# Reordering the mix stage, loading its weights in the first routing, and expert weights ahead of tokens

## The edit

- Mix weights and mask tables (`lev`, `diag`) live for the whole program. Routing a loads the weights behind its own inputs and makes the masks and the centred Wv on VectorE behind its last group; the two index tables are made among the constants. The mix no longer loads, makes or waits for them, and all four of its first inputs are loaded at once.
- In a step of the mix, VectorE assigns slots behind the factors of level 3 and the fifth take, where it did so ahead of both.
- In a step of the mix, GpSimd adds the mixed terms 8 and 9 ahead of the first two token columns' scatters, where it did so behind them.
- At the start of an expert stage, the sync queue issues two weight pieces ahead of the first token block, and half of that block's transfers (k = 1) are issued by ScalarE's queue.

```diff
--- before.py
+++ after.py
+            c(pool.iota(S.mix.rc[:, 0, :], pattern=[[0, N]], base=0, channel_multiplier=1))
+            c(pool.iota(S.mix.rc[:, 1, :], pattern=[[1, N]], base=0, channel_multiplier=0))
...
+                for dst, src in S.mix.loads:
+                    sp.dma_start(dst, src).then_inc(weights_loaded, 16)
...
+                def masks():
+                    s_i, t_i = S.mix.rc[:, 0, :], S.mix.rc[:, 1, :]
+                    for l in range(6):
+                        c(dve.tensor_scalar(bits[:, 0], s_i, l + 1, (N >> (l + 1)) - 1,
...
+                def centre_wv():
+                    dve.wait_ge(weights_loaded, 16 * len(S.mix.loads))
+                    by_head = S.mix.square[2][:, :, :].rearrange("p c (h n) -> p (c h) n", n=N)
+                    c(dve.tensor_reduce(wv_mean[:, :], by_head, AX.X, ALU.add))
...
                         assign(s)
                     if s + 4 < NG:
                         statistics(s + 4)
+                masks()
+                centre_wv()
...
-                def load(i, u, b):
+                def load(i, u, b, ks=range(DC)):
...
-                        for k in range(DC):
+                        for k in ks:
                             cs = slice(k * P + j * BLK, k * P + j * BLK + BLK)
...
-                load(0, 0, 0)
                 for k in range(2):
                     weights(0, 0, k)
+                load(0, 0, 0, (0,))
                 load_tails(0, 0)
...
+                for j in range(QUADS):
+                    cs = slice(P + j * BLK, P + j * BLK + BLK)
+                    act.dma_start(xq[0][j * BLK:(j + 1) * BLK, 1, :].rearrange("i (n d) -> i n d", d=BLK),
+                                  x_d[0][:, 0:FULL // BLK, cs]).then_inc(xq_loaded[0], 16)
                 for k in range(4):
                     weights_high(0, 0, k)
                 loop_with_ends(act, E // 2, step)
...
-                for g in range(3):
+                for g in range(4):
                     load(g)
-                for dst, src in loads:
-                    sp.dma_start(dst, src).then_inc(weights_loaded, 16)
-                load(3)
                 for j in range(PAIRS):
                     S.empty_rows(sp, "b", j)
...
-                    if s == -2:
-                        masks()
-                        centre_wv()
...
                     if live(F):
                         clamp(F, 1)
+                    factors(L, 3)
+                    keep(L, 4)
                     if live(Z):
                         assign(Z)
-                    factors(L, 3)
-                    keep(L, 4)
                     if live(F):
                         for m in range(8, 10):
...
                 for s in STEPS:
-                    if s == -1:
-                        pool.wait_ge(weights_loaded, 16 * len(loads))
...
                         scale_gates(K)
-                    if live(Z):
-                        scatter(Z, (0, 1))
                     if live(F):
                         for m in range(8, 10):
                             mix_add(F, m)
+                    if live(Z):
+                        scatter(Z, (0, 1))
                     if live(K):
                         gate(K)
                         root_spread(K)
...
-                    if s == -1:
-                        act.wait_ge(weights_loaded, 16 * len(loads))
...
                     pe.wait_ge(mixed, g * 10 + mixes[2])
-                    if g == 0:
-                        pe.wait_ge(wv_centred, 1)
...
-                    if s == -2:
-                        pe.wait_ge(weights_loaded, 16 * len(loads))
...
+class MixTables:
...
+        self.lev = sb("lev", [P, 6, N], mybir.dt.int32)
+        self.diag = sb("diag", [P, N], mybir.dt.int32)
+        self.rc = sb("rc", [P, 2, N], mybir.dt.int32)
+        self.ch = sb("ch", [P, 8, DC])
+        self.maa_w1 = sb("maa_w1", [P, DC, P + N])
+        self.maa_w2 = sb("maa_w2", [P, D])
+        self.maa_w2r = sb("maa_w2r", [N, D])
+        self.square = [sb(n, [P, DC, D]) for n in ("Wr", "Wk", "Wv", "Wo")]
...
+        self.loads = [(self.ch[:, :, :], ch_d)]
+        for j, f in enumerate(self.STRIPS + [self.REST, self.REST]):
+            self.loads.append((strip(self.maa_w1, j), strip(maa_w1_d, f)))
...
+        with ExitStack() as mix_ctx:
+            S.mix = MixTables(nc, mix_ctx, mix_weights)
```

More of the change, by code:

```diff
@@ L184, in route @@
         prefix_used = sem("prefix_used")
+        weights_loaded = sem("weights_loaded")
+        bits = sb("bits", [P, 4, N], mybir.dt.int32)
+        hits = sb("hits", [P, 2, N])
+        wv_mean = sb("wv_mean", [P, DC * H])
         dif_ready = sem("dif_ready")
@@ L217, in _ @@
                 c = Chain(dve, chain)
+                def masks():
+                    s_i, t_i = S.mix.rc[:, 0, :], S.mix.rc[:, 1, :]
+                    for l in range(6):
+                        c(dve.tensor_scalar(bits[:, 0], s_i, l + 1, (N >> (l + 1)) - 1,
+                                            ALU.logical_shift_right, ALU.bitwise_and))
+                        c(dve.tensor_scalar(bits[:, 1], t_i, l + 1, None, ALU.logical_shift_right))
+                        c(dve.tensor_scalar(bits[:, 2], s_i, l, 1, ALU.logical_shift_right, ALU.bitwise_and))
+                        c(dve.tensor_scalar(bits[:, 3], t_i, l, 1, ALU.logical_shift_right, ALU.bitwise_and))
+                        c.settle()
+                        c(dve.tensor_tensor(hits[:, 0], bits[:, 0], bits[:, 1], ALU.is_equal))
+                        c(dve.tensor_tensor(hits[:, 1], bits[:, 3], bits[:, 2], ALU.is_gt))
+                        c.settle()
+                        c(dve.tensor_tensor(S.mix.lev[:, l, :], hits[:, 0], hits[:, 1], ALU.mult))
+                        c.settle()
+                    c(dve.tensor_scalar(bits[:, 0], s_i, N - 1, None, ALU.bitwise_and))
+                    c.settle()
+                    c(dve.tensor_tensor(S.mix.diag[:, :], bits[:, 0], t_i, ALU.is_equal))
+                    c.settle()
+                def centre_wv():
+                    dve.wait_ge(weights_loaded, 16 * len(S.mix.loads))
+                    by_head = S.mix.square[2][:, :, :].rearrange("p c (h n) -> p (c h) n", n=N)
+                    c(dve.tensor_reduce(wv_mean[:, :], by_head, AX.X, ALU.add))
+                    c.settle()
+                    c(dve.tensor_scalar(wv_mean[:, :], wv_mean[:, :], 1.0 / N, None, ALU.mult))
+                    c.settle()
+                    c(dve.tensor_tensor(by_head, by_head, wv_mean[:, :].unsqueeze(2).to_broadcast([P, DC * H, N]),
+                                        ALU.subtract))
+                    c.settle()
                 def statistics(g):
@@ L952, in mix_and_route @@
         ex = [sb(f"ex{u}", [P, GQ]) for u in range(2)]
[L954 to L969, removed]
+        M = S.mix
+        lev, diag, ch, maa_w1, maa_w2, maa_w2r, gw1, dw1, dgw2, ln_g, ln_b = (
+            M.lev, M.diag, M.ch, M.maa_w1, M.maa_w2, M.maa_w2r, M.gw1, M.dw1, M.dgw2, M.ln_g, M.ln_b)
+        Wr, Wk, Wv, Wo = M.square
+        STRIPS, REST = M.STRIPS, M.REST
         PP = ctx.enter_context(nc.psum_tensor("m_PP", [P, 2, GT], F32))
@@ L974, in mix_and_route @@
         B = [ctx.enter_context(nc.psum_tensor(f"m_B{k}", [P, GT], F32)) for k in range(NBK)]
[L976 to L989, removed]
         x_loaded = [sem(f"x_loaded{u}") for u in range(XIN)]
         x_stored = [sem(f"x_stored{u}") for u in range(XOUT)]
[L993 to L996, removed]
         cleared = sem("cleared")
@@ L1147, in norm_in @@
                     moments(xin[g % XIN], st, mv, mv_ready)
[L1149 to L1175, removed]
                 def differences(g):
@@ L1210, in take @@
                         if g == 0:
-                            dve.wait_ge(masks_made, 1)
                             dve.wait_ge(cleared, 1)
@@ L1528, in scatter @@
                                 oob_is_err=False).then_inc(scattered[w], 16)
-                pool.iota(s_i, pattern=[[0, N]], base=0, channel_multiplier=1).then_inc(iotas, 1)
-                pool.iota(t_i, pattern=[[1, N]], base=0, channel_multiplier=0).then_inc(iotas, 1)
                 pool.memset(minus_half[:, :], -0.5)
@@ L2022, in _, with __init__, sb @@
                         output(K, 1)
+class MixTables:
+    STRIPS = [0, 4, 1, 2]
+    REST = 3
+    def __init__(self, nc, ctx, sources):
+        def sb(name, shape, dt=F32):
+            return ctx.enter_context(nc.sbuf_tensor(f"m_{name}", shape, dt))
+        self.lev = sb("lev", [P, 6, N], mybir.dt.int32)
[6 more added lines that the diff above has]
+        self.square = [sb(n, [P, DC, D]) for n in ("Wr", "Wk", "Wv", "Wo")]
+        self.gw1 = sb("gw1", [P, DC, N])
+        self.dw1 = sb("dw1", [P, DC, N])
+        self.dgw2 = sb("dgw2", [P, D])
+        self.ln_g = sb("ln_g", [P, D])
+        self.ln_b = sb("ln_b", [P, D])
+        ch_d, maa_w1_d, maa_w2_d, square, gw1_d, gw2_d, dw1_d, dw2_d, ln_g_d, ln_b_d = sources
```

(25 more changed lines are left out.)

## The program it belongs to

```python
def ffn(x):                                   # x is layer-normed
    vals, idx = top_k(x @ router_w.T + router_b, 2)
    pos = position of each choice within its expert; kept = pos < 1280
    packed[e, pos] = x                        # rows scattered into slots
    h = gelu(packed @ w1[e] + b1[e]);  eo = h @ w2[e] + b2[e]
    return sum over the 2 choices of gate * eo
def mix(x):                                   # x is layer-normed
    xx = shift(x) - x
    lora = tanh((x + xx * maa_x) @ maa_w1)    # 5 strips of 32
    xw, xk, xv, xr, xg = x + xx * (maa_f + lora_f @ maa_w2_f)
    r, k, v = xr @ Wr, xk @ Wk, xv @ Wv
    g = tanh(xg @ gate_w1) @ gate_w2
    w = exp(-exp(time_decay + tanh(xw @ decay_w1) @ decay_w2))
    for t: y_t = r_t @ (S + u * k_t v_t);  S = w_t * S + k_t v_t
    return (normalise(y) * ln_g + ln_b) * g @ Wo
x = x + 0.5 * ffn(ln(x));  x = x + mix(ln(x));  x = x + 0.5 * ffn(ln(x))
```

## Baseline

| | |
|---|---|
| median of 3 runs | 3132.58 us |
| the profiled execution, its time | 3135.91 us |
| its span | 3134.2 us |
| PE busy | 2798.0 us (89%) |
| DVE busy | 2007.3 us (64%) |
| ACT busy | 1569.3 us (50%) |
| POOL busy | 1263.8 us (40%) |
| mean granted TensorE clock | 0.959 of full speed |
| scatters of the mix (L1525), 128 | 152.9 us busy |
| mixing adds on POOL (L1472), 160 | 181.3 us busy |

### Profiler output for the unedited kernel

One profiled execution on the slowest core, in us unless ns is written; L12 is line 12 of the kernel. 1 busy time (PEld: TensorE's weight loads), 2 busy tenths in 40 slices (PEclk: granted clock), 3 DMA queues, 4 the chain that ended last, 5 costly groups with the idle time before them and its releaser, 6 DMA issues. The chain is left out here.

```text
span 3134.2 us, 63544 instructions
## 1 busy us (share of the span) xinstructions
PE 2798.0 (89%) x22016; PEld 2270.3 (72%) x22016; DVE 2007.3 (64%) x4585; ACT 1569.3 (50%) x2717; POOL 1263.8 (40%) x1072
## 2 busy tenths in 40 slices
PE   6627999999999986899998999974899999999997
PEld 6626888888888872567666666663788888888886
DVE  5525666666666644678888888753666666666664
ACT  5514666566556542344444444321556655656653
POOL 2671223233222233456767677644123322223233
PEclk9999999999999996999999999965999999999999
DMA  9825554445455429011111111001544545545444
GB/s 340 302 82 115 97 85 82 86 86 94 78 89 89 73 28 324 2 29 36 40 39 42 43 36 49 29 33 48 118 87 87 94 77 89 89 86 87 79 74 148
DMA packets 540965, 281.28 MB, mean 90 GB/s; under 512 B 397591, under 2 KB 503131, under 8 KB 540480
## 3 DMA queue, kind: packets, MB, share of 16 engines
q1 hardware_dynamic: 482848, 203.20, 26.1%
q0 software_dynamic: 57888, 75.16, 14.0%
HBM read 150.83 MB, written 146.41 MB: 95 GB/s over the span
## 5 line engine op out<-in xcount | busy, mean ns | idle before, releaser
L719 POOL DMA_INDIRECT acc_a<-ae_ob,ae_to x160 | 259.8, 1624 | 679.7 <-ACT ae_ob L672 614.2
L719 POOL DMA_INDIRECT acc_b<-be_ob,be_to x150 | 242.9, 1620 | 641.1 <-ACT be_ob L672 589.7
L690 ACT ACTIVATE be_h<-be_pH,b 128x512 f32<-128x512 f32 (+1 forms) x384 | 236.8, 617 | 357.8 <-PE be_pH L617 337.0
L690 ACT ACTIVATE ae_h<-ae_pH,b 128x512 f32<-128x512 f32 (+1 forms) x384 | 236.9, 617 | 344.8 <-PE ae_pH L617 330.3
L1472 POOL TENSOR_TENSOR m_xf<-m_tmp,m_xT 128x512 f32<-128x512 f32 x160 | 181.3, 1160 | 122.0 <-DVE m_tmp L1193 121.7
L1525 POOL DMA_INDIRECT slots_b<-m_row,m_sidx x128 | 152.9, 1194 | 84.1 <-issue 84.1
L1767 PEld LDWEIGHTS m_PP<-m_RP,m_KS 64*64 64x64 f32 x6656 | 122.4, 140 | 88.3 <-issue 87.2
L1767 PE MATMUL m_PP<-m_RP,m_KS 64*64 64x64 f32 x6656 | 136.8, 227 | 37.7 <-DVE m_A L1223 37.0
L424 POOL DMA_INDIRECT slots_a<-ar_row,ar_sidx x128 | 125.7, 982 | 100.9 <-issue 84.2
L617 PE MATMUL ae_pH<-ae_xT0h,ae_w_0h 128*128 128x512 f32 (+1 forms) x256 | 87.9, 343 | 75.5 <-DVE ae_xT0l L795 73.3
L1236 DVE TENSOR_TENSOR m_RP<-m_RP,m_tot 128x512 f32<-128x512 f32 x96 | 95.5, 994 | 81.9 <-PE m_PP L1767 81.8
(11 more groups left out here) (340 smaller groups left out, 9055.9 us busy)
## 6 DMA issues: line engine op xcount, KB each, us to landing
ae_stage<-in_w SPq DMA_DIRECT2D x64, 512.0 KB, 3.6
be_stage<-in_w SPq DMA_DIRECT2D x64, 512.0 KB, 3.5
slots_a<-empty SPq DMA_DIRECT2D x5, 4160.0 KB, 24.8
slots_b<-empty SPq DMA_DIRECT2D x5, 4160.0 KB, 31.5
ae_xq<-slots_a SPq DMA_DIRECT2D x256, 64.0 KB, 2.7
be_xq<-slots_b SPq DMA_DIRECT2D x256, 64.0 KB, 2.6
ar_xin<-in_x SPq DMA_DIRECT2D x16, 512.0 KB, 10.0
m_xin<-acc_a SPq DMA_DIRECT2D x16, 512.0 KB, 5.1
```

The lines of the kernel that those rows point to most:

```text
L690: t = act.activation(dst[:, 0:SIZES[b]], pH[c % 2][:, 0:SIZES[b]], ACT.Gelu, bias=S.b1[:, bass.ds(i * (2 * FC) + (u * FC + f), 1)])
L719: pool.indirect_dma_start(S.acc[tag][:, :], bass.IndirectOffsetOnAxis(ap=to[m][:, q:q + 1], axis=0), ob[m][:, q, :], None, bounds_check=T ...
```

## On the chip

The kernel needs nearly the same time, 0.33% more.

The changed kernel took 3142.72 us (median of 11 runs, 3136.69 to 3146.75), the kernel before 3132.21 us (median of 12). The ratio is 1.0033, with a 95% interval of 1.0024 to 1.0042: slower by a third of a per cent, where 3102 us had been forecast.

A forecast was written before the change was run, and what follows sets the result against it. It took TensorE to bound the mix's steady part; 8.9 us (mix start), 8.2 us (expert starts) and 13 us (steady mix) gave 30 us, from 3132.6 to 3102 us, 8 times in 10 between 3089 and 3117 us.

The forecast's parts named there:

- The earlier starts: Start of the mix and of two expert stages: TensorE begins 8.9 us and 4.1 us each (8.2 us) earlier.
- the 17.1 us of the sum: Forecast terms for the starts: 8.9 us at the mix and 8.2 us over two expert stages.
- The steady part: Mix steps: new order removes TensorE's waits, 9 us for GpSimd's input, 6 us for VectorE's products; 13 us counted.
- The way to the slower side: Mix groups: later gating product and root hold TensorE's output, 40 us less the starts' 17, ending at 3155 us; slower 0.03.

## Looking back

### Why the prediction was wrong

**The main cause.** A step of the mix is counted here from VectorE's first take (its first copy of a group's products) to the next. In GpSimd's new order the adds of the mixed terms come first, and GpSimd stands idle for 4.9 us until VectorE has made these terms; before, it issued four scatters in that time. The gate product behind them so runs 3 us later in each step (36.5 to 38.9 us behind the first take, 33.5 to 35.9 us before). There it meets one instruction of VectorE, the decay factor that follows TensorE's products of level 5, in those steps in which TensorE's clock was at half for 6.83 us from the router's logits on. The factor then takes 3.1 us instead of 0.69 us, and all that follows it comes later. With a second drop of the clock behind it the step takes 59.0 us instead of 54.9 us. Putting the gate product alone ahead of the scatters, with everything else as changed, took 3119.9 us against 3142.7 us. Undoing both reorderings took 3115.7 us. So the reorderings cost 27 us, and moving the product back won 22.8 us of them, 20.8 us in the steady steps. Either reordering alone also makes the product later, by 2 us (from 35.7 us with GpSimd's, from 35.5 us with VectorE's).

**Held factor and clock.** The two costs can be told apart. From the next factor (that of level 6) to the next first take, a steady step takes 12.9 us when the clock does not drop in it, 14.2 us with a drop of 3.41 us, and 15.2 us with one of 6.83 us. In the changed kernel three of eleven steps in a row had a held factor, which brought the factor of level 6 from 42.0 us to 44.6 to 44.9 us: about 8 us in all. These three and three others had such a late drop of the clock: 10 us in all. That a held factor alone costs time is shown by the kernel with VectorE's reordering alone: two of its steps had a held factor and no late drop, and took 56.6 us instead of 54.9 us. In that kernel the factor was held in all eleven of these steps, and it took 3157.1 us.

**The earlier starts: right.** The forecast was that TensorE would begin the mix 8.9 us earlier for want of a wait on weights, and each expert stage 4.1 us earlier. The mix's own share was 8.9 us (its first transpose came 14.8 us earlier, its input 5.9 us earlier). Counted from the last scatter ahead of it, the first matmul of the first expert stage came 5.1 us earlier and that of the second 2.4 us earlier, 7.5 us together against 8.2 us. With the starts alone the kernel took 3115.7 us, 16.3 us under 3132.0 us, against the 17.1 us of the sum. It comes so near in part by luck, since a few us of other stages that the forecast left out are in it too.

**The steady part: the step that failed.** The forecast said that TensorE bounds a step, took two rows of its waits, 9.3 us for GpSimd's mixed input and a fifth of 30.2 us for VectorE's products, and subtracted them, 13 us in all. Instead this part lost: from the second to the last of the 16 first takes it took 782.3 us, against 764.8 us before and 761.6 us with the earlier starts alone. The first wait did go; the second did not fall (27.1 us against 26.6 us in the same stretch). But taking a wait away shortens no step, because TensorE's list does not set a step's length. With the old order and 0.46 us of work added to TensorE in each step the steps stayed at 54.6 us. What sets it, by the traces, is VectorE's chain from the choice of experts to the last takes, and that begins when VectorE is free of GpSimd's products: 38.9 us behind the first take in the old order, where the factor is held for 3.76 us but starts at 32.7 us, and 38.7 us in the changed kernel's steps in which the factor slips through, where a small scalar instruction is held instead. This line pair of the changed kernel shows the second case:

```profile
1479.56 2.86 DVE L1255 TENSOR_SCALAR m_mvar<-m_var 128x16 f32<-128x16 f32 x1
...
1480.01 2.37 POOL L1493 TENSOR_TENSOR m_Y<-m_Y,m_G 128x1024 f32<-128x1024 f32 x1
```

The scalar instruction takes 0.17 us when GpSimd leaves it alone. So the changed kernel's steps without a late drop took 54.4 to 54.7 us, as before, and the 13 us counted for this part were worth nothing even there.

**The way to the slower side: named, and given too small a chance.** The forecast's own rival was that the gate product would come later with scatters and waits ahead of it, at 2.5 us in each of 16 groups, and end at 3155 us; it had 3% behind it. It came later by 3 us. The loss is not 40 us because only the steps that also had a long drop by the logits met it. Of eleven steps in a row from the fourth on, three took 59 us, the three that follow one of these took 55.5 to 57.1 us (with a late drop, and no held factor), and five took about 54.5 us. The forecast expected TensorE's output to be held; it was VectorE's factor.

**The end of the mix.** The forecast had no term for it. VectorE now assigns slots later, and with that the last scatter began 127.8 us behind the last first take, where it began 122.6 to 122.9 us behind it in every kernel with VectorE's old order. These 5 us stayed when the gate product was moved back.

**The clock was not in the sum.** The forecast used durations at full clock only. Time at half clock between 1280 and 2000 us rose from 27 us to 75 us. With up to 1.9 us more waiting in a step, by an interleaving of logits and values, it rose to 102 us and the kernel took 3167.7 us; with three wide products of no use added to each step it fell to 10 us and the kernel took 3123.0 us. The Trainium skill, "TensorE: Matmul & The Clock Gate", section "A second HAM failure mode: psum-queue depth-cycling", tells of a kernel in which frequent small idles between groups of products make the clock swing between its two levels. The drop at 1663.87 us, behind waits of 1.05, 0.44 and 1.12 us, is of that kind. But the kernel before waited 1.02, 0.46, 0.45 and 1.12 us in the same part of each of eight steps, and its clock did not drop; so such waits alone do not tell when it does.

**What stays open.** What brings a drop was not found: neither the early one by the logits, nor the late one, which came behind 1.6 us of waits in one kernel and did not come behind 3.05 us in another, nor why the kernel before had eight steps in a row with none. Experts b took 923.5 us from the first matmul to the last, 917.9 us before. No run was made for it; over the seven other kernels of this case, all with the changed kernel's code for that stage, it took 917.0 to 922.5 us, so a few us of any difference in time may come from there.

### What to carry to other kernels

A row of waits says who ended a wait, not that the step gets shorter without it; first find what sets the step's length, by adding a little work to the engine in question and seeing whether the step grows. Compare waits over the same stretch. When pieces are moved within a GpSimd list, look up what VectorE does in the new place: products of the two over SBUF hold each other up, and an instruction of 0.2 us can take 3 us. Where the granted clock falls in a steady loop, count its drops in both kernels before any wait is priced, and look where in the step they fall: one drop can cost nothing and the next over a microsecond.

### What the runs showed of the hardware

- TensorE's clock fell to half again and again while the engine was 93% busy over the stretch, with no wait longer than 2.2 us in the rows of its waits.
- A drop costs what its place makes it cost. One of 3.41 or 6.83 us that began 26 to 29 us into a step added at most 0.6 us where no factor was held behind it (54.6 us without, 54.4 to 55.2 us with it). One behind the factor of level 6 added 1.1 to 1.4 us (3.41 us long) or 2.4 us (6.83 us long) in each kernel that had it.
- Adding 2.3 us of useless wide products to each of the steps made the kernel 19.7 us faster (3142.7 to 3123.0 us).
- VectorE's product of two SBUF tensors took 0.69 us alone, 3.10 us beside GpSimd's gate product, and 3.76 us beside GpSimd's adds and the product behind them; a scalar instruction over 16 elements took 2.86 us instead of 0.17 us. GpSimd slowed as well: the gate product took 2.80 us instead of 2.36 us where it ran beside VectorE's products.
